# Retention: all eight masked copies of the queries on ScalarE, none on VectorE

**Profiler page.** One profiled execution on the slowest core, in us unless ns is written; L12 is line 12 of the kernel. 1 busy time (PEld: TensorE's weight loads), 2 busy tenths in 40 slices (PEclk: granted clock), 3 DMA queues, 4 the chain that ended last, 5 costly groups with the idle time before them and its releaser, 6 DMA issues. The chain is left out here.

```text
span 1321.3 us, 15066 instructions; the slowest of 8 cores (1304.4 to 1321.3 us)
## 1 busy us (share of the span) xinstructions
PE 1021.6 (77%) x4857; PEld 497.1 (38%) x4857; DVE 826.7 (63%) x2076; ACT 494.2 (37%) x716; POOL 305.7 (23%) x208
## 2 busy tenths in 40 slices
PE   4957477777666768867858999699975999956987
PEld 2212123223425443434522333466751244332336
DVE  4799898987677562734657895421246787446514
ACT  4735132332310233343321567433332355531343
POOL 0068498886000530420050000000001000020000
PEclk9667679989758787878966899699985688875558
DMA  2245456663400000001152110000034110001000
GB/s 78 103 159 150 120 156 188 199 189 112 158 0 34 2 1 0 0 2 45 69 162 70 43 33 2 9 0 1 1 129 113 38 37 2 2 1 49 1 1 4
DMA packets 26542, 81.44 MB, mean 62 GB/s; under 512 B 5705, under 2 KB 11337, under 8 KB 25625
## 3 DMA queue, kind: packets, MB, share of 16 engines
q1 hardware_dynamic: 25937, 80.15, 20.3%
q10 hardware_dynamic: 528, 0.34, 0.1%
HBM read 74.58 MB, written 3.93 MB: 59 GB/s over the span
## 5 line engine op out<-in xcount | busy, mean ns | idle before, releaser
L662 DVE TENSOR_TENSOR_SCAN scratch<-psum,scratch 128x1024 f32<-128x1024 f32 x64 | 145.0, 2280 | 3.2 <-POOL scratch L583 2.8
L528 ACT ACTIVATE psum<-weights,small 128x1024 f32<-128x1024 f32 x64 | 71.5, 1118 | 166.1 <-DVE scratch L662 166.1
L1416 ACT ACTIVATE scratch<-psum 128x1024 f32<-128x1024 f32 (+1 forms) x96 | 88.5, 953 | 102.1 <-PE psum L1373 65.7
L2331 DVE SCALAR_TENSOR_TENSOR x_stream<-psum,expert_weights,x_stream 128x128 f32<-128x128 f32 x192 | 54.1, 344 | 98.1 <-PE psum L2243 86.3
L405 PE MATMUL psum<-products,constants 128*128 128x512 f32 x176 | 100.8, 709 | 18.1 <-DVE products L670 18.1
L2243 PEld LDWEIGHTS psum<-weights,scratch 128*128 128x128 f32 x832 | 100.7, 194 | 20.6 <-issue 14.0
L2243 PE MATMUL psum<-weights,scratch 128*128 128x128 f32 x832 | 105.0, 280 | 1.6 <-DVE expert_weights L2164 0.5
L1442 DVE TENSOR_REDUCE small<-psum 128x1 f32<-128x512 f32 x128 | 84.8, 686 | 23.7 <-PE psum L1352 22.8
L1352 PE MATMUL psum<-weights 72*128 72x512 bf16 (+3 forms) x192 | 68.5, 415 | 32.9 <-DMA weights<-q_parts 15.9
L2288 ACT ACTIVATE scratch<-psum,weights 128x512 f32<-128x512 f32 x80 | 55.0, 688 | 88.0 <-PE psum L2228 88.0
L2228 PE MATMUL psum<-scratch,weights 128*128 128x512 f32 (+1 forms) x192 | 76.5, 547 | 3.9 <-ACTq L2274 2.2
(11 more groups left out here) (381 smaller groups left out, 1907.6 us busy)
## 6 DMA issues: line engine op xcount, KB each, us to landing
normed<-bc_rows SPq DMA_DIRECT2D x43, 512.0 KB, 5.0
normed_again<-bc_rows SPq DMA_DIRECT2D x31, 512.0 KB, 4.9
normed_t<-bc_rows SPq DMA_DIRECT2D x10, 512.0 KB, 5.9
weights<-in_retention SPq DMA_DIRECT2D x1, 5066.5 KB, 15.7
weights<-in_wide_experts SPq DMA_DIRECT2D x1, 4193.0 KB, 13.5
weights<-in_gated_layer SPq DMA_DIRECT2D x1, 3868.5 KB, 12.6
weights<-k_parts SPq DMA_DIRECT2D x24, 96.0 KB
weights<-q_parts SPq DMA_DIRECT2D x24, 96.0 KB
```

The costliest lines, as they stand in the source:

```text
L528: nc.scalar.activation(decay[m % 2], delta[b][:, k, :], ACT.Exp, scale=neg_a[:, k, n:n + 1]).then_inc(s_dec, 1)
L662: nc.vector.tensor_tensor_scan(state[:, m % DEPTH, :], decay[m % 2], inp[:, m % DEPTH, :], 0.0, ALU.mult, ALU.add).then_inc(s_st, 1)
L1416: nc.scalar.activation(room_of(n, t)[:, 2 * pair:2 * pair + 2, 0:w], c.psum[:, first:first + 2, 0:w], ACT.Exp, scale=SCORE_SCALE).then_inc ...
```

**Starting point.**

- time, median of 3 runs (range): 1318.67 us (1311.99 to 1318.71)
- the profiled execution, its own time: 1323.03 us
- its span on the slowest core (core 7): 1321.3 us
- spans of the eight cores: 1304.4 to 1321.3 us
- mean granted TensorE clock of the cores: 0.786 to 0.816
- PE busy, share of the span: 1021.6 us, 77%
- DVE busy: 826.7 us, 63%
- ACT busy: 494.2 us, 37%
- POOL busy: 305.7 us, 23%

**Computes.**

```python
Q = _apply_xpos(jnp.einsum('bld,hde->bhle', X, Wq), sc, sin, cos, False)
K = _apply_xpos(jnp.einsum('bld,hde->bhle', X, Wk), sc, sin, cos, True)
V = jnp.einsum('bld,hdv->bhlv', X, Wv)
scores = jnp.einsum('bhle,bhme->bhlm', Q, K) * D[None]
Y = jnp.einsum('bhlm,bhmv->bhlv', scores, V)
mu = jnp.mean(Y, axis=-1, keepdims=True)
var = jnp.var(Y, axis=-1, keepdims=True)
Yn = (Y - mu) * jax.lax.rsqrt(var + EPS)
```

**Change tried.** The helper that made a masked copy on either engine goes. ScalarE makes four copies of the first half and then four of the second. VectorE begins with the small `memset` and then scales the turned keys. TensorE waits for one count of four copies, in place of two counts of two. The values computed are the same.

```diff
@@ retention_stage
-        def masked(engine, half, m):
-
-            dst, src, scale = grp(q_masked[:, m, :], half), grp(q_t, half), w["side_mask"][:, m:m + 1]
-            if engine is nc.scalar:
-                return nc.scalar.activation(dst, src, ACT.Copy, scale=scale)
-            return nc.vector.tensor_scalar(dst, src, scale, None, ALU.mult)
...
@@ tensor: scores(i)
                 half = i // PER_BANK
-                pe.wait_ge(s_qa, 2 * (half + 1))
-                pe.wait_ge(s_qv, 2 * (half + 1))
+                pe.wait_ge(s_qm, SIDE * (half + 1))
...
@@ vector
             nc.vector.memset(eps, LN_EPS).then_inc(s_eps, 1)
-            for m in (2, 3):
-                masked(nc.vector, 0, m).then_inc(s_qv, 1)
             for half in range(HALVES):
                 dve.wait_ge(s_turn, half + 1)
                 nc.vector.tensor_tensor(quad(k_tok, half), bank4(KEY_BANK + half), each(w["k_decay"]), ALU.mult).then_inc(s_k, 1)
-            for m in (2, 3):
-                masked(nc.vector, 1, m).then_inc(s_qv, 1)
             keep(0)
...
@@ scalar
             for half in range(HALVES):
-                for m in (0, 1):
-                    masked(nc.scalar, half, m).then_inc(s_qa, 1)
+                for m in range(SIDE):
+                    nc.scalar.activation(grp(q_masked[:, m, :], half), grp(q_t, half), ACT.Copy, scale=w["side_mask"][:, m:m + 1]).then_inc(s_qm, 1)
             act.wait_ge(s_eps, 1)
```

More of the change, by code:

```diff
@@ L1844, in retention_stage @@
     every = lambda row: row.unsqueeze(1).to_broadcast([P, NTB, P])
-    with c.stage(name, "turned k_ready summed update_ready state_ready q_decayed q_masked_act q_masked_dve scores kept wide_ready wide_copied turned_back "
+    with c.stage(name, "turned k_ready summed update_ready state_ready q_decayed q_masked scores kept wide_ready wide_copied turned_back "
                        "eps_ready total_ready centered squared var_ready std_ready scale_ready gate_ready normed") as (block, sems):
-        (s_turn, s_k, s_sum, s_up, s_st, s_qd, s_qa, s_qv, s_s, s_kept, s_wide, s_copy, s_back,
+        (s_turn, s_k, s_sum, s_up, s_st, s_qd, s_qm, s_s, s_kept, s_wide, s_copy, s_back,
          s_eps, s_tot, s_cent, s_sq, s_var, s_std, s_rs, s_gate, s_norm) = sems
-        def masked(engine, half, m):
-            dst, src, scale = grp(q_masked[:, m, :], half), grp(q_t, half), w["side_mask"][:, m:m + 1]
-            if engine is nc.scalar:
-                return nc.scalar.activation(dst, src, ACT.Copy, scale=scale)
-            return nc.vector.tensor_scalar(dst, src, scale, None, ALU.mult)
         @block.sync
```

**Forecast.** TensorE's wait for the masked copies was taken to lie on the path; 4.6 us from earlier scores and 2.4 us from the clock, together 7.0 us, gave 1318.67 - 7.0 = 1311.7 us, range 1305.5 to 1317.5 us.

**After the run.** Faster: a run takes 0.69% less time than it did.

The changed kernel takes 1307.03 us (median of 6 runs) against 1318.06 us for the kernel before (median of 6). The ratio is 0.9931, with a 95% interval of 0.9909 to 0.9952: 9.1 us less, between 6.3 and 12.0 us. One of the six runs of the changed kernel (1372.42 us) was a slow one, with four cores at a mean clock of 0.73 to 0.74, and is left out of the ratio. The spans of the eight cores in the profiled execution went from 1304.4 to 1321.3 us down to 1293.2 to 1305.8 us.

The account below looks back on a forecast made before the run.

Parts of the forecast that it names:

- The start of the scores: TensorE's wait for masked copies: scores begin near 451.6 instead of 453.99, 2.3 us earlier a layer, 4.6 us for two.
- The clock: TensorE's scores and sums: a shorter wait may keep it high, up to 2.5 us a layer, counted at half, 1.2 us.
- the way to a slower kernel: Shifted work meets low-clock stretches elsewhere on the slowest core, time near 1320 us; slower by over 0.5% had chance 0.05.

**Why the time fell as it did, and where the prediction was right or wrong.**

**The main cause.** The masked copies that TensorE waited for were ready 2.65 us earlier in each of the two retention stages, and because the wait was then short TensorE's clock stayed high, worth another 2.5 us or so at the first result. Counted from the start of the stage the scores begin after 2.60 us in place of 5.25, and ScalarE's first copy of a result comes after 7.4 us in place of 12.3 to 12.7. Of this gain of about 5.1 us a layer, 3.6 to 3.9 us are still there some stages later: from one retention stage to the next it is 85.4 us (85.1 in a repetition) in place of 89.0 us in the mean of the cores, and from the second one to the norm stage after its feed-forward layer 64.1 us in place of 68.0. That makes 7.5 to 7.8 us of the 9.1 us measured (6.3 to 12.0), against the 7.0 us of the forecast.

**The start of the scores: right in its mechanism, a little small.** I predicted 2.3 us a layer, with the scores at 451.6 us in place of 453.99. It is 2.65 us. The first four copies end 2.56 us after ScalarE's start, as forecast; I had allowed 0.33 us for the hand-over from ScalarE to TensorE, and it took 0.06 us. With the whole change left in and only the scores made to wait for all eight copies (start at 5.04 us), the first copy of a result went back to 12.3 to 12.7 us and the clock to 0.50, while VectorE stood idle for 5.21 us. So the gain comes through TensorE's wait, and VectorE's shorter program alone gives none of it.

**The clock: the mechanism was right and the gross size too small.** I said that the clock might stay high, up to 2.5 us a layer, and counted half, 1.2 us. It stayed at 1.00 on all eight cores in both layers; the scores took 1.13 us in place of 2.08 and the sums 1.97 in place of 3.68. With late scores and idle matmuls that kept TensorE busy through the wait, the first copy came at 10.94 us; without them, though the scores then started 1.1 us sooner, at about 12.3. So the clock alone is worth about 2.5 us at that point. The Trainium skill ("TensorE: Matmul & The Clock Gate", section "What's actually happening") says that the clock is halved or released by how busy the engine has been of late; these two runs agree, since only the idle matmuls parted them.

**A step that the sum lacked: part of the gain is given back.** The prediction named this only as the way to a slower kernel. It happens in part: of 5.2 us at the first copy, 3.6 us were left at the next layer in the mean of the cores. The product with the output weights took 3.6 us in place of 3.1 in that mean, and the feed-forward product 9.9 in place of 9.1. On some cores the first of them lost (3.61 us in place of 2.75, at a mean granted clock of 0.55 in place of 0.73), on others only the second of them (9.89 us in place of 8.67). What is given back is, for the most part, the clock's gain and not the earlier start. With the scores late in both, idle matmuls made the first copy 1.4 us earlier and the next layer 0.1 us later. With the clock high in both, scores that start 3.55 us earlier made the next layer 3.3 us earlier (85.4 us in place of 88.7). So the start is kept nearly whole, and of the clock's 2.5 us some 1.0 us is left in the first layer: the idle matmuls cost 1.1 us of later start and 0.1 us at the next layer. Why the clock falls later where it has stayed high in the head is not shown. The forecast of 3.5 us a layer and 7.0 us in all stands beside 3.6 to 3.9 a layer and 7.5 to 7.8 in all. That it lies so near is partly luck: the clock was halved as a chance of staying high, and it stayed high everywhere and then gave back half or more.

**VectorE: a point that was overlooked.** The prediction said nothing of VectorE's copies of the second half. In the kernel before they held the first multiplication with the decay back to 7.93 us, 0.6 us behind the end of the scores:

```profile
454.96 1.77 DVE L1855 TENSOR_SCALAR scratch<-scratch,weights 128x512 f32<-128x512 f32 x2
...
456.66 1.21 DVE L1946 TENSOR_TENSOR scratch<-psum,weights 128x1024 f32<-128x1024 f32 x1
...
459.72 0.69 DVE L1978 TENSOR_TENSOR scratch<-psum,weights 128x512 f32<-128x512 f32 x1 [0.82 <-PE psum L1930]
```

At the low clock this cost nothing at the first copy, since VectorE waited again, for the sums, which ended only at 456.00 + 3.68 = 459.68 us. At the high clock it costs more the earlier the scores start. With the kernel before and TensorE kept busy (scores at 6.15 us), the first copy came at 11.42 us, 0.5 us later than with the scores equally late and no copies on VectorE. With GpSimd made to wait for VectorE's first two copies (scores at 1.37 us), the multiplication started only at 6.06 us, and the first copy came 8.2 us after the scores' start, against 4.8 us in the changed kernel. So taking the second half's copies off VectorE as well is part of what the change is worth: without it the earlier start would have been caught there.

**Why VectorE's copies were slow.** The two copies that took 5.07 us ran beside GpSimd's products. When GpSimd was made to wait for them they took 0.88 us, the scores started at 1.37 us, and the next two copies took 4.11 us in their turn. ScalarE made its copies at 0.63 to 0.64 us apiece in either kernel with GpSimd at work. The change helps for that reason: it takes VectorE out of the collision and puts the copies where there is none.

**What stays open.** The two ratios, 0.9931 (0.9909 to 0.9952) and 0.9902 (0.9867 to 0.9936), are 9.1 and 13.0 us, and the stages account for 7.5 to 7.8 us. The whole-kernel ratios of such runs can be off by several microseconds: late scores with TensorE kept busy came to 0.9936, 8.5 us less than the kernel before, while its two stages show under 1 us. An estimate that leaves out the cores at a lower clock is steadier. Over all recorded executions, the cores whose mean granted clock was 0.812 or more had a mean span of 1298.3 and 1298.0 us in the two series of the changed kernel, and of 1305.9 and 1305.6 us in the kernel before, on the two chips with enough executions: 7.3 to 7.9 us less, which is what the stages give. By the same measure late scores with TensorE kept busy gained nothing (1305.7 us), and the kernel in which GpSimd waited gained about 4 us (1301.5 us). With a bound of 0.810 or 0.814 these differences move by about 1 us. In the profiled executions, after the second layer the rest of the span is 705.4 us before and 704.1 and 706.9 us with the change: no difference. So no run shows a gain beyond the two stages. How much less the slowest of eight cores takes, which is the metric, stays less well known: the cores start this stage 15 us apart, and the mean start itself scatters from 445.9 to 449.2 us over the seven profiled executions, with the same code ahead of it.

**What to carry to other kernels.**

A wait on TensorE's path has two prices, its length and the clock that it lets fall. Here the length was kept nearly whole to the next layer, and half or more of the clock's part was lost again as slower matmuls in the stages behind, so price the clock by the next stages and not by the stretch itself. Two engines that share work at the head of a stage are no faster than one if one of them collides with a third: here ScalarE alone made four copies in 2.6 us, while VectorE needed 5.1 us for two beside GpSimd. Before a wait is shortened, look at what the next engine in the chain still has in front of its part: with copies left on VectorE, scores that started at 1.4 us were taken up only at 6.1 us. Mark the way stations of a stage in both traces and subtract them, for several cores and both layers: gains of 1 to 3 us at the head were down to 0.3 to 0.4 us at the next layer in three of the variants, and one of these kept 3.5 us in the second layer.

**What was unexpected in the hardware.**

A copy that takes VectorE about 0.45 us (0.88 for two) took 2.5 us beside GpSimd, about the length of one GpSimd product, while VectorE's scaling of the keys, read from PSUM, took 0.64 us each beside the same engine. Keeping TensorE busy with matmuls that nobody needs kept the clock at 1.00 through the head of the stage and gave 1.4 us there, and yet nothing at the next layer. Some 20 to 30 us after the head, the two kernels that differed only in these idle matmuls ran the output product at a granted clock of 0.77 (without them) and 0.57 (with them) in the mean of the cores.
